# Softmax rows of the first row block scaled on VectorE, the first weights loaded in four pieces, the last row blocks apart, and new orders in a transformer-like kernel

## The chip, the cores and the metric

The kernel runs on one Trainium2 chip, the same program on its 8 cores, each on 2 of the 16 sequences; the cores exchange nothing. The time is that of the slowest core in device microseconds, a median over runs.

## The reference

Per sequence of 256 rows by 256 columns, all in float32:

```python
x = x + attention(layernorm(x))     # 16 query heads, 4 key/value heads, 128 wide, causal
x = x + ffn(layernorm(x))           # down(silu(gate(x)) * up(x)), 1024 wide
x = x + rwkv_block(layernorm(x))    # time mixing over k, v, r; then channel mixing
x = x + ffn(layernorm(x))           # the same weights
# attention: q, k = rope(layernorm_per_head(q, k)); softmax(q k^T / sqrt(128) + causal mask) v; w_o
```

## The kernel before

**Data.** A core holds its 2 sequences (`x`) as 2 row blocks of 128 rows each. Every float32 product on TensorE is made of three passes of a rounded type: each operand is split in a rounded half (`_hi`, a copy, on ScalarE) and a rest (`_lo`, a subtraction, on VectorE or GpSimd), and `products` multiplies hi by hi, lo by hi and hi by lo. So each tile costs a copy and a subtraction before TensorE may have it.

**Stages.** Attention runs over 8 pairs `t` of a head group (4 query heads, 1 key, 1 value) and a sequence (`ORDER`). For a pair, `project` makes the 4 query heads of row block 0 (u=0), of row block 1 (u=1), and keys and values (u=2) in two banks in turn; VectorE takes the statistics of each (`moment`), GpSimd the root and the shift (`power`, `shift`), ScalarE normalises (`normalise`), VectorE and GpSimd share the rotary products (`first`, `second`, `rotate`), TensorE turns the result (`turnq`), and it is split in halves (`qhi`, `qlo`). `scores` follow, `maxima` on VectorE, `exps` on ScalarE, `rinv` on VectorE, then `even` on ScalarE multiplies the probabilities by the inverse sums; TensorE turns them (`turnp`, which waits for `p_ready`), they are split (`phi`, `plo`), `sums` multiplies them with the values, the result is split (`ohi`, `olo`), and `out` applies the output weights. Row block 0 attends to 128 keys, so its probabilities are 4 tiles of 128x128 in `probs[:, 0, :]`; those of row block 1 are 4 tiles of 128x256. `even` made either with one ScalarE instruction for each head.

After attention each sequence goes through the feed-forward layer (`up`, `silu`, `gate`, `hhi`, `hlo`, `down`, eight slices each), the RWKV block (`rstat`, `ryhat`, `rturn`, `rshift`, `mix`, `mixhi`, `mixlo`, `proj`, `rout`, `yadd`, `yhat`, `key`, `cr`, `val`, `gain`) and the feed-forward layer again; numbers 0 and 1 are the first pass, 2 and 3 the second. `fadd` adds a layer's output to `x`, and SyncE stores a sequence once its last `fadd` is done.

**What sets the order.** The four tables `TENSOR_ORDER`, `SCALAR_ORDER`, `GPSIMD_ORDER` and `VECTOR_ORDER` hold for each engine the stages in the order in which it executes them. A stage waits on semaphores for its inputs, and all that stands behind it on its engine waits too. Where a stage may run on VectorE or on GpSimd (`SHARED`), the table that names it decides. `warm.n` are n products of zeros on TensorE with no consumer; with `.1` they are in the RWKV part. Weight transfers are issued by SyncE in the order of its code.

**Head.** SyncE loads x of sequence 0, the identity, the first weight group (`wg_raw`, two chunks `k` of 128x768: 512 columns of query weights and 256 of key and value weights), the rotary tables, x of sequence 1, then more weights. `project` of u=0 waits for the rests of both chunks with all 768 columns.

Of the kernel before, what the change touches and what calls it, by code (L numbers as in the profile page):

```python
# [50 lines left out]
SHARED = ("wglo", "wolo", "fwlo", "rwlo", "mixlo", "orest", "klo", "hlo", "diff", "xyadd", "tables", "first",  # L51
# [39 lines left out]
def stages_of(text):  # L91
# [20 lines left out]
    down.1.5 proj.0.0 down.1.6 down.1.7 proj.0.1 proj.0.2 rturn.1.0 warm.4.1 rout.0 warm.8.1 proj.1.0 rturn.0.1
    proj.1.1 proj.1.2 key.0.0 key.0.1 key.0.2 rout.1 key.0.3 cr.0 val.0.0 rturn.1.1 val.0.1 val.0.2 val.0.3
    key.1.0 key.1.1 key.1.2 key.1.3 fturn.2 cr.1 up.2.0 up.2.1 up.2.2 val.1.0 val.1.1 up.2.3 up.2.4 val.1.2
    down.2.0 val.1.3 down.2.1 down.2.2 up.2.5 up.2.6 down.2.3 up.2.7 fturn.3 down.2.4 down.2.5 up.3.0 up.3.1
    down.2.6 up.3.2 down.2.7 up.3.3 down.3.0 down.3.1 up.3.4 down.3.2 up.3.5 up.3.6 down.3.3 up.3.7 down.3.4
# [65 lines left out]
    mixlo.1.4 fxhat.2 fxlo.2 gate.2.0 klo.1.0 gate.2.1 klo.1.2 hlo.2.0 klo.1.1 klo.1.3 hlo.2.1 gate.2.2 gate.2.3  # L182
    gate.2.4 gain.1 hlo.2.3 hlo.2.4 fstat.3 gate.2.5 fxhat.3 gate.2.6 hlo.2.5 fxlo.3 gate.2.7 hlo.2.6 gate.3.0
    hlo.2.7 gate.3.1 hlo.3.0 fadd.2 gate.3.2 hlo.3.1 gate.3.3 hlo.3.3 gate.3.4 gate.3.5 hlo.3.4 gate.3.6 hlo.3.5
    gate.3.7 hlo.3.6 hlo.3.7 fadd.3
""")


# [1103 lines left out]
```

## Time and profile before

| | us |
|---|---|
| median of 3 runs (277.04 to 277.18) | 277.04 |
| the profiled execution, whole | 277.31 |
| its span, slowest core (8 cores: 274.6 to 275.2) | 275.2 |
| TensorE busy in the span | 259.6 (94%) |
| VectorE busy | 206.9 (75%) |
| ScalarE busy | 192.6 (70%) |
| GpSimd busy | 126.2 (46%) |

The span runs from the first to the last instruction of the slowest core; the whole execution is 2.1 us more. Busy time of TensorE includes the products of zeros. The engines' shares are means over stages that have different limits, so they are read by stretches.

### The profile page before, as it was taken

To read this page: it belongs to the slowest core of one execution; us is meant where nothing else is said; L and a number is where in the kernel's file an instruction comes from. 1 tells how busy PE (TensorE), PEld (TensorE's weight loads), DVE (VectorE), ACT (ScalarE), POOL (GpSimd) and SP (SyncE) were. 2 spreads that over 40 slices of the span, in tenths; PEclk is the share of its full clock that TensorE was granted. 3 is DMA by queue.
4 is the path that set the end of the run, shared out by engine and by line. 5 is a ranking of instruction groups with operands and counts; after the bars stand their busy time and mean duration, and the time that the engine had idled before them with its cause. 6 is when DMAs were issued, how large, how long until landed. Compare 5 with 4: busy or idle time off the path is not lost.

```text
span 275.2 us, 5645 instructions; the slowest of 8 cores (274.6 to 275.2 us)
## 1 busy us (share of the span) xinstructions
PE 259.6 (94%) x1915; PEld 234.6 (85%) x1915; DVE 206.9 (75%) x643; ACT 192.6 (70%) x503; POOL 126.2 (46%) x140
## 2 busy tenths in 40 slices
PE   8959998999999999999999999999689999999993
PEld 2645787989989898998879999999569999999993
DVE  2698999998989697799684458998999884455432
ACT  1457999999899999898989975358449527234331
POOL 2148898898977969414910541125182310011100
PEclk9977999999999999999999999999999999999999
DMA  6999220000002000200493000000000000000101
GB/s 154 300 306 319 66 100 4 1 0 2 1 0 80 0 2 1 68 12 0 129 266 107 0 2 0 1 2 0 4 0 0 2 1 2 0 2 0 40 2 38
DMA packets 5292, 13.87 MB, mean 50 GB/s; under 512 B 656, under 2 KB 1936, under 8 KB 5264
## 3 DMA queue, kind: packets, MB, share of 16 engines
q1 hardware_dynamic: 5264, 13.51, 16.3%
q8 instruction: 15, 0.25, 0.4%
q14 instruction: 13, 0.11, 0.1%
HBM read 12.99 MB, written 0.52 MB: 49 GB/s over the span
## 4 chain that ended last, share of the span: by engine, by line
PE 71%; ACT 12%; DVE 10%; issue 3%; POOL 2%; ACTq 0%; POOLq 0%
PE bank L206 59%; PE bank L778 4%; PE bank L642 4%; PE bank L615 3%; ACT probs L854 3%; ACT probs L865 3%; ACT qn L832 2%; DVE q_stats L1007 1%; PE bank L573 1%; POOL m L412 1%; ACT qT_hi L808 1%; PE bank L628 1%; DVE mixf L1155 1%; DVE wg_lo L447 1%; DVE q_mv L1012 1%
## 5 line engine op out<-in xcount | busy, mean ns | idle before, releaser
L206 PE MATMUL bank<-xT_hi,fw_hi 128*128 128x256 f32 x128 | 36.5, 286 | 0.3 <-DVE xT_lo L1116 0.3
L206 PE MATMUL bank<-xT_lo,fw_hi 128*128 128x256 f32 x128 | 36.0, 281 | 0.0
L206 PE MATMUL bank<-xT_hi,fw_lo 128*128 128x256 f32 x128 | 36.0, 281 | 0.0
L832 ACT ACTIVATE qn<-bank,minus,rstd 128x128 f32<-128x128 f32 x80 | 31.1, 481 | 4.7 <-POOL minus L961 4.6
L966 POOL TENSOR_TENSOR rstd<-qve,half 128x4 f32<-128x4 f32 (+1 forms) x24 | 24.3, 1011 | 16.5 <-DVE below L1016 16.2
L1122 DVE TENSOR_TENSOR f_h<-f_h,bank 128x256 f32<-128x256 f32 x32 | 13.4, 418 | 22.8 <-ACT f_h L879 22.7
L491 POOL TENSOR_TENSOR f_h_lo<-f_h,f_h_hi 128x256 fp32r<-128x256 f32 x7 | 6.0, 862 | 51.8 <-ACT f_h_hi L884 51.8
L865 ACT ACTIVATE probs<-bank,negmax 128x128 f32<-128x128 f32 (+1 forms) x64 | 26.9, 446 | 1.8 <-DVE negmax L1081 1.7
L206 PE MATMUL bank<-wg_hi,xT_hi 128*128 128x512 f32 (+1 forms) x64 | 23.7, 371 | 1.7 <-ACT qn L832 1.7
L206 PEld LDWEIGHTS bank<-xT_hi,fw_hi 128*128 128x128 f32 x128 | 24.1, 188 | 1.1 <-DVE xT_lo L1116 1.1
L884 ACT CAST f_h_hi<-f_h 128x256 fp32r<-128x256 f32 x32 | 13.0, 407 | 16.1 <-PE bank L206 13.3
L854 ACT ACTIVATE probs<-probs,rinv 128x128 f32<-128x128 f32 (+1 forms) x64 | 24.3, 493 | 0.0
L206 PEld LDWEIGHTS bank<-xT_lo,fw_hi 128*128 128x128 f32 x128 | 24.1, 188 | 0.0
L206 PEld LDWEIGHTS bank<-xT_hi,fw_lo 128*128 128x128 f32 x128 | 24.1, 188 | 0.0
L879 ACT ACTIVATE f_h<-bank 128x256 f32<-128x256 f32 x32 | 12.3, 385 | 16.6 <-PE bank L206 14.3
L206 PE MATMUL bank<-wg_hi,xT_lo 128*128 128x512 f32 (+1 forms) x64 | 22.2, 347 | 0.0
L206 PE MATMUL bank<-wg_lo,xT_hi 128*128 128x512 f32 (+1 forms) x64 | 22.1, 345 | 0.0
L206 PE MATMUL bank<-qT_hi 128*128 128x128 f32 (+1 forms) x64 | 20.2, 316 | 0.0
L426 POOL TENSOR_TENSOR m<-qn,tabB 128x512 f32<-128x512 f32 (+1 forms) x14 | 16.9, 1210 | 5.8 <-ACT qn L832 5.8
L778 PE MATMUL bank<-idle 128*128 128x512 bf16 x59 | 17.9, 461 | 1.3 <-POOL top L982 1.3
L1007 DVE BATCH_NORM_STATS2 q_stats<-bank 128x6 f32<-128x128 f32 x80 | 18.1, 285 | 1.0 <-PE bank L206 1.0
L412 POOL TENSOR_TENSOR m<-qn,tabA 128x512 f32<-128x512 f32 x13 | 17.7, 1374 | 2.4 <-DVE tabC L395 2.4
(170 smaller groups left out, 955.0 us busy)
## 6 DMA issues: line engine op xcount, KB each, us to landing
wg_raw<-w_group SPq DMA_DIRECT2D x8, 384.0 KB, 7.6
fw_raw<-w_ffn SPq DMA_DIRECT2D x6, 512.0 KB, 15.1
rw_raw<-w_rwkv SPq DMA_DIRECT2D x6, 512.0 KB, 7.8
wo_raw<-w_out SPq DMA_DIRECT2D x4, 512.0 KB, 7.0
x<-x_in SPq DMA_DIRECT2D x2, 256.0 KB, 5.5
rope<-rope_in SPq DMA_DIRECT2D x1, 512.0 KB, 8.0
out<-x SPq DMA_DIRECT2D x2, 256.0 KB, 3.1
rw_raw<-w_rwkv SPq DMA_DIRECT2D x1, 256.0 KB, 11.4
```

The source lines that it names most:

```text
L206: mm = pe.matmul(out, lhs[a], rhs[b], start=first and n == 0, stop=last and n == 2, skip_group_check=True)
L412: eng.tensor_tensor(m1[:, u, 0:n * D].rearrange("p (h d) -> p h d", d=D), qn[:, u, 0:n * D].rearrange("p (h d) -> p h d", d=D), a, ALU.mul ...
L426: eng.tensor_tensor(o[:, :, ::-1, :], q, b, ALU.mult).then_inc(split("second", t, u)[0], 1)
L778: pe.matmul(G[0][:, :] if tail else W[:, :], idle[:, 0:P], idle[:, :], start=True, stop=True, skip_group_check=True)
L832: a = act.activation(qn[:, u, h * D:(h + 1) * D], bank[:, at:at + D], ACT.Identity, scale=rstd[:, u, h:h + 1], bias=minus[:, u, h:h + 1])
L854: a = act.activation(pr, pr, ACT.Copy, scale=rinv[:, b * REP + h:b * REP + h + 1])
L865: a = act.activation(probs[:, u, h * keys:(h + 1) * keys], bank[:, h * keys:(h + 1) * keys], ACT.Exp, bias=negmax[:, r:r + 1], accum_out=r ...
L879: act.activation(f_h[:, t % 2, :], G[t % 2][:, 0:SEQ], ACT.Silu).then_inc(silu, 1)
L884: act.copy(f_hs[0][:, d % 2, :], f_h[:, d % 2, :]).then_inc(h_hi, 1)
L966: pool.tensor_tensor(rstd[:, u, 0:n], qve[:, u, 0:n], half[:, 0:n], ALU.pow).then_inc(rstd_ready, 1)
L1007: a = dve.bn_stats(q_stats[:, u, h, :], bank[:, at:at + D])
L1122: dve.tensor_tensor(h, h, G[t % 2][:, SEQ:2 * SEQ], ALU.mult).then_inc(h_made, 1)
```

## The change

Four edits and a new order on every engine.

1. `even` keeps only row block 1. Row block 0 is scaled by `norm` on VectorE: one product of the 128x512 tile with the four inverse sums, each broadcast over 128 keys.
2. The first weight group comes in four transfers: the query columns of both chunks, then the key and value columns of both. `project` of u=0 waits for the query columns' rests alone, u=2 for `kvlo`. `kvhi` waits for both transfers of key and value columns.
3. The last `down` (layer 3) puts its two row blocks in two banks, `fadd.3` adds them apart, each as soon as it is done, and each is stored by a transfer of its own, 128x256.
4. 11 of the 22 products of zeros in front of `turnx.0` are gone.

```diff
         def wg_rest(eng, g, k):
             eng.wait_ge(wg_hi, NK * g + k + 1)
-            b = g % WG_BUFS
-            eng.tensor_tensor(wg[1][:, b, k, :], wg_raw[:, b, k, :], wg[0][:, b, k, :].bitcast(F32),
+            b, part = g % WG_BUFS, slice(0, QC if g == 0 else GW)
+            eng.tensor_tensor(wg[1][:, b, k, part], wg_raw[:, b, k, part], wg[0][:, b, k, part].bitcast(F32),
...
+                def kv_round(k, _):
+                    act.wait_ge(kv_loaded, NK * 16)
+                    act.copy(wg[0][:, 0, k, QC:GW], wg_raw[:, 0, k, QC:GW]).then_inc(kv_hi, 1)
...
-                for s in range(NSEQ):
-                    sp.wait_ge(f_added, NSEQ + s + 1)
-                    sp.dma_start(out[s].rearrange("(b p) c -> p b c", p=P), x[:, s * NB:(s + 1) * NB, :]).then_inc(stored, 16)
-                sp.wait_ge(stored, NSEQ * 16)
+                sp.wait_ge(f_added, NSEQ + 1)
+                sp.dma_start(out[0].rearrange("(b p) c -> p b c", p=P), x[:, 0:NB, :]).then_inc(stored, 16)
+                for b in range(NB):
+                    sp.wait_ge(f_added, NSEQ + b + 2)
+                    sp.dma_start(out[1, b * P:(b + 1) * P, :], x[:, NB + b, :]).then_inc(stored, 16)
...
-                def even(t, b):
-
-                    act.wait_ge(r_ready, NB * t + b + 1)
+                def even(t, _):
+
+                    act.wait_ge(r_ready, NB * t + 2)
                     for h in range(REP):
-                        pr = probs[:, 1 + h // 2, (h % 2) * SEQ:(h % 2 + 1) * SEQ] if b else probs[:, 0, h * P:(h + 1) * P]
-                        a = act.activation(pr, pr, ACT.Copy, scale=rinv[:, b * REP + h:b * REP + h + 1])
-                    a.then_inc(p_ready[b], 1)
+                        pr = probs[:, 1 + h // 2, (h % 2) * SEQ:(h % 2 + 1) * SEQ]
+                        a = act.activation(pr, pr, ACT.Copy, scale=rinv[:, REP + h:REP + h + 1])
+                    a.then_inc(p_ready[1], 1)
...
+                def norm(t, b):
+                    dve.wait_ge(r_ready, NB * t + b + 1)
+                    keys = (b + 1) * P
+                    pr = probs[:, b:2 * b + 1, :].rearrange("p u (h k) -> p (u h) k", k=keys)
+                    by = rinv[:, b * REP:(b + 1) * REP].unsqueeze(2).broadcast_to([P, REP, keys])
+                    dve.tensor_tensor(pr, pr, by, ALU.mult).then_inc(p_ready[b], 1)
...
+                    if n == LAST_FFN:
+                        for b in range(NB):
+                            dve.wait_ge(last_down, b + 1)
+                            dve.tensor_tensor(rows(n % 2, b), LAST_ACC[b], rows(n % 2, b), ALU.add).then_inc(f_added, 1)
+                        return
```

Of the tables, the rest of the diff, three places are shown.

VectorE, the head, from the statistics of the first query bank (`moment.0.0`) to the second; `wg_lo` at 128x768 is `wglo.1.0`, the rest of the second group's first chunk. Before:

```order
L1007 BN_STATS q_stats<-bank0 128x6 x4
L1010 MEMSET spare 128x1
L1012 BN_AGGR q_mv<-q_stats 128x2 x4
L1015 TENSOR_REDUCE qve<-q_mv 128x4
L1016 TENSOR_REDUCE below<-q_mv 128x4
L447 TENSOR_TENSOR wg_lo<-wg_raw,wg_hi 128x768
L1022 TENSOR_SCALAR rope<-rope 128x2x128
L1038 TENSOR_SCALAR f_xhat<-x,ln_mv,ln_rstd 128x256 x2
L1007 BN_STATS q_stats<-bank1 128x6 x4
```

After:

```order
L1039 BN_STATS q_stats<-bank0 128x6 x4
L1042 MEMSET spare 128x1
L1044 BN_AGGR q_mv<-q_stats 128x2 x4
L1047 TENSOR_REDUCE qve<-q_mv 128x4
L1048 TENSOR_REDUCE below<-q_mv 128x4
L1070 TENSOR_SCALAR f_xhat<-x,ln_mv,ln_rstd 128x256 x2
L1054 TENSOR_SCALAR rope<-rope 128x2x128
L1039 BN_STATS q_stats<-bank1 128x6 x4
```

`wglo.1.0` has gone to a later place on VectorE.

GpSimd, pairs 2 and 3; `rstd` is a root (`power`), 128x4 for a query block and 128x2 for the keys. Before, from the root of pair 3's second query block to that of its keys:

```order
L966 TENSOR_TENSOR rstd<-qve,half 128x4
L961 TENSOR_TENSOR minus<-below,rstd 128x4
L447 TENSOR_TENSOR wg_lo<-wg_raw,wg_hi 128x768
L426 TENSOR_TENSOR m2<-qn,tabB 128x4x2x64
L966 TENSOR_TENSOR rstd<-qve,half 128x2
```

After, ahead of the root of pair 2's second query block, and from ahead of pair 3's second to its keys:

```order
L446 TENSOR_TENSOR m1<-m1,m2 128x256
L467 TENSOR_TENSOR fw_lo<-fw_raw,fw_hi 128x1024
L998 TENSOR_TENSOR rstd<-qve,half 128x4
...
L446 TENSOR_TENSOR m1<-m1,m2 128x512
L452 TENSOR_TENSOR wg_lo<-wg_raw,wg_hi 128x768
L998 TENSOR_TENSOR rstd<-qve,half 128x4
L993 TENSOR_TENSOR minus<-below,rstd 128x4
L462 TENSOR_TENSOR wo_lo<-wo_raw,wo_hi 128x1024
L998 TENSOR_TENSOR rstd<-qve,half 128x2
```

Two rests of 1024 columns, `fwlo.1` and `wolo.0`, have come to GpSimd from VectorE, ahead of the root of pair 3's keys.

VectorE in the RWKV block, from the last rest of sequence 0's time mixing (`mix02_lo`, `orest.0`) to sequence 0's channel mixing (`mix00_lo`, `mixlo.0.3`). Before:

```order
L481 TENSOR_TENSOR mix02_lo<-mixf0,mix02_hi 128x256 x2
L1155 SCALAR_TENSOR_TENSOR mixf1<-yh1,cols,hT1 128x256 x4
L1194 SCALAR_TENSOR_TENSOR y0<-bank2,y0 128x512
...
L1038 TENSOR_SCALAR yh0<-y0,r_mv0,r_rstd0 128x256 x2
L1163 TENSOR_SCALAR th1<-bank3,cols 128x256 x2
L497 TENSOR_TENSOR yh0<-hT0 128x256 x2
```

After:

```order
L491 TENSOR_TENSOR mix02_lo<-mixf0,mix02_hi 128x256 x2
L1200 SCALAR_TENSOR_TENSOR mixf1<-yh1,cols,hT1 128x256 x4
L485 TENSOR_TENSOR mix10_lo<-mixf1,mix10_hi 128x256 x2
L1239 SCALAR_TENSOR_TENSOR y0<-bank2,y0 128x512
...
L1070 TENSOR_SCALAR yh0<-y0,r_mv0,r_rstd0 128x256 x2
L1208 TENSOR_SCALAR th1<-bank3,cols 128x256 x2
L485 TENSOR_TENSOR mix12_lo<-mixf1,mix12_hi 128x256 x2
L507 TENSOR_TENSOR yh0<-hT0 128x256 x2
```

Two rests of sequence 1 (`mixlo.1.0`, `mixlo.1.2`), which GpSimd made, stand in VectorE's row now. On TensorE `proj.1.1` has moved ahead of the second `rturn` of sequence 0, and the 4 and 8 products of zeros around `rout.0` have changed places.

## Rows read from the trace of the kernel before

**Rows 1.** Page, busy time of each engine; answer on cores, core, span, granted clock

```profile
PE 259.6 (94%) x1915; PEld 234.6 (85%) x1915; DVE 206.9 (75%) x643; ACT 192.6 (70%) x503; POOL 126.2 (46%) x140
```

```profile
core 6: 275.0 us, clock 1.000
core 7: 275.2 us, clock 0.988
```

**Rows 2.** Windows: stretch, its length, then busy us of each engine, granted clock

```profile
13.10:27.80 14.70, 11.27 (x48) 7.39 (x47) 13.55 (x62) 9.81 (x20) 9.31 (x11) 0.77 0.98 309
27.80:62.10 34.30, 32.30 (x223) 27.66 (x221) 32.30 (x125) 33.56 (x98) 30.66 (x33) 1.00 0.09 32
...
134.00:145.00 11.00, 9.94 (x73) 8.66 (x72) 8.59 (x21) 9.68 (x29) 4.23 (x3) 1.00 0.93 260
...
191.00:208.00 17.00, 13.40 (x99) 11.15 (x99) 15.10 (x47) 9.52 (x24) 8.16 (x11) 1.00 0.01 1
208.00:271.40 63.40, 63.02 (x528) 62.23 (x526) 36.73 (x96) 27.64 (x63) 7.00 (x9) 1.00 0.02 5
```

**Rows 3.** Timeline of VectorE in the head: start, length, instruction, idle before

```profile
11.50 0.42 DVE L1027 BATCH_NORM_STATS2 ln_stats<-x 128x6 f32<-128x256 f32 x1 [0.34 <-issue]
...
13.14 0.89 DVE L1007 BATCH_NORM_STATS2 q_stats<-bank 128x6 f32<-128x128 f32 x4 [0.40 <-PE bank L206]
...
14.63 0.95 DVE L447 TENSOR_TENSOR wg_lo<-wg_raw,wg_hi 128x768 fp32r<-128x768 f32 x1
```

**Rows 4.** Chain that ended last, in the stretch of the first pairs

```profile
43.61 1.17 ACT probs L854 x4
```

```profile
59.04 3.06 ACT probs L854 x8
62.10 0.04 issue
62.14 1.53 PE bank L642 x12
```

**Rows 5.** Timelines: VectorE and ScalarE around the first scaled probabilities

```profile
42.84 0.68 DVE L412 TENSOR_TENSOR m<-qn,tabA 128x512 f32<-128x512 f32 x1
43.44 1.01 DVE L1053 TENSOR_TENSOR qT_lo<-bank,qT_hi 128x512 fp32r<-128x512 f32 x2
```

```profile
47.48 1.79 ACT L854 ACTIVATE probs<-probs,rinv 128x256 f32<-128x256 f32 x4
```

**Rows 6.** Groups of instructions on GpSimd by line and shape; the mean is the second number

```profile
L412 POOL TENSOR_TENSOR m<-qn,tabA 128x512 f32<-128x512 f32 x13 | 17.7, 1374 | 2.4 <-DVE tabC L395 2.4
...
L457 POOL TENSOR_TENSOR fw_lo<-fw_raw,fw_hi 128x1024 fp32r<-128x1024 f32 x4 | 9.5, 2386 | 0.0
```

**Rows 7.** Timelines of GpSimd and VectorE where both read tiles of SBUF

```profile
62.91 1.29 POOL L441 TENSOR_TENSOR m<-m 128x512 f32<-128x512 f32 x1
```

```profile
63.34 1.40 DVE L441 TENSOR_TENSOR m<-m 128x512 f32<-128x512 f32 x1
```

**Rows 8.** Chain that ended last, near the end of attention

```profile
134.16 2.91 ACT probs L854 x8
```

**Rows 9.** Chain that ended last, in the RWKV block

```profile
198.12 2.14 DVE mixf L1155 x4
...
203.80 0.68 PE bank L573 x4
...
207.66 9.97 PE bank L206 x84
```

**Rows 10.** The end: the last of the chain; transfers with KB and us to landing

```profile
271.36 0.69 DVE x L1126
```

```profile
out<-x SPq DMA_DIRECT2D x2, 256.0 KB, 3.1
...
ident<-ident_in SPq DMA_DIRECT2D x1, 64.0 KB, 2.3
```

More of the change, by code:

```diff
@@ L49 @@
 NT = len(ORDER)
-SHARED = ("wglo", "wolo", "fwlo", "rwlo", "mixlo", "orest", "klo", "hlo", "diff", "xyadd", "tables", "first",
+SHARED = ("kvlo", "wglo", "wolo", "fwlo", "rwlo", "mixlo", "orest", "klo", "hlo", "diff", "xyadd", "tables", "first",
           "second", "biased", "rotate")
@@ L112 @@
[L112 to L116, printed above, removed]
+    warm.11 turnx.0 warm.2 warm.9 project.0.0 project.0.1 warm.5 turnx.1 project.0.2 project.1.0 warm.7
@@ L155 @@
[L155 to L156 removed]
+    lnroot.0 lnroot.1 power.0.0 shift.0.0 kvlo.0 power.0.1 shift.0.1 power.0.2 shift.0.2 first.0.0 power.1.0
+    shift.1.0 rotate.0.1 power.1.1 shift.1.1 rotate.0.2 first.1.1 power.1.2 shift.1.2 second.1.1 first.1.0
+    second.1.2 power.2.0 shift.2.0 rotate.1.2 fwlo.1 power.2.1 shift.2.1 second.2.0 power.2.2 first.2.1
@@ L157 @@
+    second.6.0 shift.6.2 power.7.0 first.6.1 shift.7.0 rotate.6.0 rotate.6.1 power.7.1 shift.7.1 first.7.0
+    second.7.0 wolo.3 power.7.2 shift.7.2 second.7.2 first.7.2 rotate.7.2 fwlo.0 fwlo.4 froot.0 hlo.0.0 fwlo.5
+    hlo.0.3 rwlo.0 froot.1 hlo.0.7 rwlo.4 rroot.0.0 rroot.0.1 hlo.1.7 rwlo.5 rroot.1.0 rroot.1.1 mixlo.1.1
+    yroot.0 klo.0.1 yroot.1 froot.2 klo.1.3 hlo.2.0 hlo.2.3 froot.3 hlo.2.7 hlo.2.6 hlo.3.2 hlo.3.5
 """)
 VECTOR_ORDER = stages_of("""
-    lnstat.0 lnx.0 wglo.0.0 wglo.0.1 xlo.0 lnstat.1 moment.0.0 wglo.1.0 scaled lnx.1 moment.0.1 tables.1
@@ L160 @@
-    tables.0 second.0.0 moment.0.2 xlo.1 vlo.0 rotate.0.0 second.0.1 moment.1.0 second.0.2 first.0.2 moment.1.1
-    qlo.0.0 fwlo.1 qlo.0.1 qlo.0.2 wglo.1.1 moment.1.2 maxima.0.0 second.1.1 vlo.1 moment.2.0 maxima.0.1
-    rinv.0.0 maxima.0.2 first.1.2 rotate.1.1 moment.2.1 qlo.1.0 first.2.0 qlo.1.1 qlo.1.2 moment.2.2 rinv.0.1
-    wglo.2.0 second.2.1 maxima.1.0 plo.0.0 vlo.2 moment.3.0 maxima.1.1 first.2.2 olo.0.0 plo.0.1 moment.3.1
-    plo.0.2 rotate.2.2 second.3.0 rinv.1.0 qlo.2.0 maxima.1.2 qlo.2.1 moment.3.2 rinv.1.1 qlo.2.2 wolo.0 olo.0.1
@@ L185 @@
-    gate.3.7 hlo.3.6 hlo.3.7 fadd.3
+    lnstat.0 lnx.0 xlo.0 wglo.0.0 wglo.0.1 kvlo.1 lnstat.1 moment.0.0 lnx.1 scaled moment.0.1 tables.1 xlo.1
+    tables.0 moment.0.2 vlo.0 second.0.0 moment.1.0 first.0.1 rotate.0.0 second.0.1 moment.1.1 second.0.2
+    wglo.1.0 first.0.2 wglo.1.1 qlo.0.0 second.1.0 moment.1.2 qlo.0.1 qlo.0.2 vlo.1 moment.2.0 maxima.0.0
+    rotate.1.1 maxima.0.1 rotate.1.0 first.1.2 wglo.2.0 moment.2.1 rinv.0.0 maxima.0.2 qlo.1.0 qlo.1.1 norm.0.0
+    rinv.0.1 qlo.1.2 moment.2.2 first.2.0 second.2.1 vlo.2 plo.0.0 maxima.1.0 moment.3.0 maxima.1.1 second.2.2
@@ new lines @@
+    maxima.4.0 olo.2.1 maxima.4.1 plo.3.0 moment.6.0 plo.3.1 first.5.1 second.5.1 rotate.5.1 moment.6.1 plo.3.2
+    olo.3.0 maxima.4.2 rinv.4.0 add.2 first.5.2 norm.4.0 qlo.5.0 rinv.4.1 qlo.5.1 moment.6.2 qlo.5.2 vlo.6
+    plo.4.0 olo.3.1 second.6.1 moment.7.0 first.6.0 first.6.2 maxima.5.0 plo.4.1 second.6.2 add.3 plo.4.2
+    maxima.5.1 maxima.5.2 olo.4.0 moment.7.1 rinv.5.0 qlo.6.0 norm.5.0 rotate.6.2 olo.4.1 fwlo.3 rinv.5.1
+    qlo.6.1 rotate.7.0 qlo.6.2 plo.5.0 moment.7.2 plo.5.1 plo.5.2 vlo.7 maxima.6.0 second.7.1 olo.5.0 first.7.1
@@ L584, in project @@
                             pe.wait_ge(*split("wglo", g, k))
+                    if g == 0 and u == 2:
+                        for k in range(NK):
+                            pe.wait_ge(*split("kvlo", k))
                     for b in ((u,) if u < 2 else range(NB)):
```

176 lines of the change are left out of this document (97 added, 79 removed).

## The prediction

> **What bounds the kernel now.** I read the page's busy times first, then the windows, and only then the chain. TensorE is busy for 259.6 of 275.2 us [rows 1], so the question is where it is not. The windows [rows 2] split the span in kinds. From 208.0 to 271.4 TensorE misses 0.4 us of 63.4: there nothing but less TensorE work would help, and the change removes none there. From 27.8 to 62.1 it is idle for 2.0 us, and the modelled ends of matmuls hide more (its weight loads are busy for 27.7 of 34.3), while ScalarE works 33.6 us of 34.3, VectorE 32.3 and GpSimd 30.7: all three are nearly full, ScalarE most. The chain there is a string of ScalarE and VectorE instructions that ends in eight products of `even` from 59.04 to 62.10, upon which TensorE turns the probabilities at 62.14 [rows 4]. From 134 to 145 TensorE is idle for 1.1 us, with the same eight products in the chain [rows 8]. From 191 to 208 it is idle for 3.6 us, beside products of zeros, while the chain runs over VectorE, which is busy for 15.1 of 17.0 us [rows 2, 9].
>
> **The front, up to 62.1 us.** The start first. VectorE takes the statistics of x of sequence 1 at 11.50, as that transfer lands, and those of the first query bank at 13.14, as TensorE has it [rows 3]. With the rest of x made ahead of the weights' rests, and these for 512 columns only, TensorE can begin about 0.6 us sooner; but the transfer still lands at about 11.5, its own statistics take some 1.1 us, and the change keeps them ahead. So the first `moment` starts at about 12.6: a gain of 0.5 (bounds 0 and 0.6). Less than that if the key and value columns land late, since `kvhi` waits for both and the second query chunk's copy is queued behind it on ScalarE.
>
> The 11 products of zeros are priced at 0. They hide the clock, and the clock hides nothing here: core 7 has a mean granted clock of 0.77, so between its levels of 1.2 and 2.4 GHz, from 13.1 to 27.8 [rows 2], and 0.988 over the whole, core 6 has 1.000 throughout, and their spans are 275.2 and 275.0 us [rows 1]. So a stretch at the low level costs at most 0.2.
>
> VectorE then loses `wglo.1.0` (0.95 [rows 3]) from between the first two `moment`s; it comes back later, ahead of pair 2, so it is no saving in sum. Counted by the tables from the first `moment` to that of pair 3's keys, VectorE gives up one rest of 1024 columns (1.1, twice a 512-wide step), two products of 512, one of 256 and a reciprocal, and gets four products of 512 (one is `norm.0.0`) and two of 256. A 512-wide one takes 0.60 from start to start (42.84 to 43.44 [rows 5]), a 256-wide one about 0.33. Sum: +3.06 - 2.75 = +0.3. VectorE is idle for 1.15 and 2.0 us in the two windows, 3.1 together [rows 2]. ScalarE is relieved: four products of 128x128 take 1.17 [rows 4], two groups of them up to 62.1 make 2.3, and one weight copy moves behind. Much of VectorE's idle time is waiting for halves that ScalarE makes; I let half of it go, 1.6 (bounds 0 and 3.1). So the keys of pair 3 are measured 0.5 - 0.3 + 1.6 = 1.8 sooner. From there to the end of the second `even` the new order puts `norm.1.0` and a few steps ahead of the reciprocal (0.5 more than before), and then four products of 128x256, 1.8 [rows 5]. That `even` ends about 1.3 sooner. TensorE has also `project.4.1` ahead of this wait now, which stood behind it: six matmuls of 512 columns, about 1.4 us of work. It needs GpSimd's root for pair 3's keys in time, so I count half, 0.7. **Front: -2.0**, with bounds +1.5 (rival 2) and -4.1.
>
> **The middle, 62.1 to 191.** Six more groups leave ScalarE for VectorE, 1.17 against 0.60 each. TensorE is the full engine here, so most is worth nothing. The exception is at 134.16: eight products, 2.91 [rows 8], of which four stay (1.8 at most). That is 1.1 shorter, and TensorE was idle for 1.1 in this window [rows 2]. VectorE does `norm` earlier, but carries 4.8 us more there (eight times 0.60); it was busy for 8.6 of 11.0. **-0.7** (bounds 0 and -1.1). In the passes of the feed-forward layer more rests of `f_h` go to GpSimd and others come back; two slots cover them, and the windows leave only 0.4 us to lose or win: 0.
>
> **The RWKV block, 191 to 208.** The path runs over VectorE: four products of `mix` 198.12 to 200.26, `yadd.0`, its statistics, a root, `yhat`, TensorE's turn at 203.80, the shifted tile, `mix.0.3`, and at 207.66 TensorE starts on work that has no gap afterwards [rows 9]. Now `mixlo.1.0` stands ahead of `yadd.0` and `mixlo.1.2` ahead of the difference that follows the turn, each two subtractions of 0.33, so 0.66 and 0.66, on VectorE, where they were GpSimd's. Against that `proj.1.0` is ready about 0.4 sooner, and `proj.1.1` fills the wait for the turn; but TensorE's work is the same, and what starts at 207.66 hangs on the lengthened path. The second 0.66 falls partly in the wait for ScalarE's shifted tile. **+0.7** (bounds -0.4 and +1.3).
>
> **The end.** The last `fadd` is 0.69 for 512 columns, starts at 271.36, and the store lands 3.1 us after its issue, for 256 KB [rows 10]. With the blocks apart the second one's addition is 256 wide, 0.42 by the same rate, so 0.27 sooner. Its store is 128 KB. Between 64 KB (2.3) and 256 KB (3.1) [rows 10] a straight line gives 2.6, 0.5 less. SyncE issues the two stores one behind the other, at some 0.4 each; the first begins about 0.4 sooner than the second may, so up to 0.2 is lost in the queue. **-0.5** (bounds -0.1 and -0.8). The Trainium skill ("DMA: Bandwidth & Descriptors", the section on the anatomy of one DMA) gives a fixed part of about 2.0 us and 436 GB/s; by that 128 KB fewer save 0.3 instead of 0.5, and the end's sum would be -0.3.
>
> **Sum.** -2.0 - 0.7 + 0.7 - 0.5 = -2.5. The profiled execution's span of 275.2 becomes 272.7, its 277.31 becomes 274.8; the median of the runs is 0.27 lower, so 274.5.
>
> **Rivals.** (1) The relief of ScalarE is worth nothing in the front. Then the half of VectorE's idle time stays, and `project.4.1` waits as long as it did. For it: VectorE was 94% busy there [rows 2] and gets more. Against it: the chain's last 3.06 us before 62.1 are ScalarE's own. The front gives 0 to -0.5; sum -0.5 to -1.0; 276.3 with a spread to 277.4, mostly within 0.2%.
>
> (2) GpSimd becomes the bound in the front. It gets `fwlo.1` and `wolo.0` (2.4 each), one 512-wide and one 256-wide product and `kvlo.0` (1.3, 0.7, 0.7), and gives four 512-wide and one 256-wide: +1.7 by 1.3 for a 512-wide step (1.37 on the mean) and 2.39 for a rest of 1024 [rows 6]. It was busy for 30.7 of 34.3 us [rows 2]. And it loses time to VectorE: VectorE's addition at 63.34 took 1.40 beside a GpSimd addition of 62.91 to 64.20, where its width asks for 0.68 [rows 7, 5]. Each `norm` reads two tiles of SBUF too and can wait, or hold GpSimd up, by 0.7; two of them make 1.4. If GpSimd has less than 3 us of idle time to give up in the front, its roots come later than now, and `normalise`, `turnq` and `scores` behind them: +1.7 and up to +1.4 more, less the 0.5 at the start and up to 1 of idle time, so +1.5 in the front, and with +0.7 and -0.5, and nothing in the middle, +1.7: 278.7. The Trainium skill ("SBUF — State Buffer", the section on who interferes with whom) says that a VectorE instruction with two SBUF inputs and a GpSimd instruction that reads SBUF exclude each other for the whole instruction; by that rule all eight products are exposed. The trace agrees in this one pair of rows, but one and the same product at 42.84 took 0.68, unhindered.
>
> (3) The three engines give up all their idle time in the front, and the RWKV block loses nothing: -4.1 - 1.1 - 0.5 and a little, but not all at once; about -4.6: 272.4.
>
> **Chances.** Forecast (274.5, spread 273 to 276.3) 0.58; rival 1 0.16; rival 2 0.17; rival 3 0.09. About 0.2%, 0.55 us, is what a measurement of this kernel can tell from no change: 276.5 to 277.6. Faster: 0.58 + 0.09 + a third of rival 1 = 0.72. Same: 0.12. Slower: rival 2 nearly whole, 0.16. The range leaves out half of rival 3 and most of rival 2: 272.5 to 277.5.
>
> **What will show it.** Right: `probs<-probs,rinv` on VectorE at about 0.60 to 0.68 in the mean; the second `even` ends at 60.5 to 61; the first window of TensorE's solid work starts 2 us sooner; the turn of 203.80 comes less early than the stages ahead of it; store of 128 KB in about 2.6. Wrong: the new product above 1.0 in the mean, or GpSimd's additions longer and busier than VectorE from 27 to 60 (rival 2); VectorE without idle time and `even` ending past 61.5 (rival 1); a TensorE clock at the low level longer than before with a path that now hangs on TensorE; the second weight copy waiting for key columns past 10 us.

## The result, and the profile after

The changed kernel takes 273.44 us (273.38 to 273.75, 4 runs) against 277.11 us (277.04 to 277.29, 4 runs) before: a ratio of 0.9869 (0.9852 to 0.9886), so 3.6 us faster. The forecast was 274.5. The time is that of the slowest of 8 cores, whose start varies by a microsecond from core to core; where kernels lie closer than that, the text below also uses the median of the spans of all cores in all executions, in short the core median: 271.0 here. Some executions in which one die ran at a lower clock throughout are left out.

The page after, its busy times and the chain's shares by engine:

```profile
PE 256.3 (94%) x1904; PEld 232.9 (86%) x1904; DVE 211.3 (78%) x656; ACT 183.4 (68%) x473; POOL 129.9 (48%) x138
...
PE 72%; DVE 9%; POOL 6%; ACT 4%; DMA 3%; issue 3%; SPq 2%; ACTq 0%; POOLq 0%; DVEq 0%
```

Against [rows 1] ScalarE has lost 9.2 us, VectorE has gained 4.4 and GpSimd 3.7. The windows after, with the bounds of [rows 2] set earlier by the lead at each; columns as there, but with the whole stretch from 62.1 to 191 in the third:

```profile
12.90:26.90 14.00, 11.30 (x55) 7.93 (x53) 13.62 (x65) 8.89 (x18) 8.15 (x12) 0.88 0.99 301
26.90:59.90 33.00, 30.40 (x216) 26.40 (x215) 31.47 (x117) 31.46 (x91) 31.93 (x33) 1.00 0.13 46
59.90:188.60 128.70, 128.30 (x983) 120.72 (x981) 109.68 (x311) 101.28 (x276) 73.77 (x69) 1.00 0.13 36
188.60:205.00 16.40, 13.42 (x96) 10.80 (x95) 15.21 (x50) 9.42 (x23) 5.50 (x6) 1.00 0.01 1
```

In the second window ScalarE is no longer the fullest engine: 31.5 of 33.0 us where it was 33.6 of 34.3 [rows 2]; GpSimd now is, with 31.9. VectorE's idle time in the first two windows has fallen from 3.15 us to 1.9. In the third TensorE misses 0.4 us of 128.7. In the chain after, the string of ScalarE's instructions of [rows 4] is gone:

```profile
41.24 1.29 DVE qT_lo L1085 x2
42.53 0.61 DVE probs L1128
43.14 0.04 issue
43.19 0.65 PE bank L663 x4
...
58.81 0.44 PE bank L663 x4
59.25 2.75 PE bank L207 x12
62.00 0.87 PE bank L663 x8
62.88 1.19 PE bank L207 x10
```

The first probabilities are turned at 43.19, not at 44.8 (the end of the four products in [rows 4]), and from there on the chain is TensorE alone. At 62.00 only row block 1 of pair 1 is left to turn; row block 0 (0.44) and a projection (half of the 2.75) are already done, which stood behind 62.14 [rows 4]. So 62.14 - 62.00 + 0.44 + 1.4 = 2.0 us are gained by then. Counted by the columns of matmuls done, without the zeros, the slowest core after is 1.9 us ahead of the slowest before at 62.14, 2.0 at 143 (on the way it swings between 1.8 and 2.9, as the orders differ) and 2.6 at 191. The solid stretch starts 2.8 us sooner (207.66 [rows 9] against 204.88), the last matmul ends 3.1 sooner (271.32 against 268.24), and the span is 3.8 shorter.

The scaled probabilities, from the groups by line and shape of the kernel after (count, busy us, mean ns):

```profile
L886 ACT ACTIVATE probs<-probs,rinv 128x256 f32<-128x256 f32 x32 | 14.0, 539 | 0.0
...
L1128 DVE TENSOR_TENSOR probs<-probs,rinv 128x512 f32<-128x512 f32 x8 | 6.3, 784 | 0.1
```

One `norm` takes 0.68 unhindered, and five of the eight do within 0.02. The last two stand beside GpSimd's rests of 1024 columns and take 0.88 and 1.24. The chain near the end of attention holds a wait that before did not have:

```profile
120.95 1.60 ACT probs L886 x4
122.56 0.95 ACT wo_hi L827
...
123.58 2.39 POOL wo_lo L462
125.96 0.65 POOL rstd L998
...
131.41 0.44 PE bank L636 x2
```

The root of pair 7's keys stands behind the rest `wolo.3` on GpSimd, and TensorE's queue behind that.

In the RWKV block the chain holds one of the two rests that came to VectorE, then the turn and the start of the solid stretch:

```profile
196.86 0.76 DVE mix_lo L485 x2
...
201.03 0.68 PE bank L591 x4
...
204.88 10.12 PE bank L207 x84
```

The stores of the run after, KB each and us from issue to landing:

```profile
out<-x SPq DMA_DIRECT2D x1, 256.0 KB, 2.6
out<-x SPq DMA_DIRECT2D x2, 128.0 KB, 2.2
```

### The profile page after: what moved, and what is told of

It reads as the page before. It is cut to its first block, busy times and chain, and to the rows that moved or that the text cites. A ratio compares the mean times of both kernels' runs of the same rounds, so it can differ in the third digit from the quotient of the medians.

```text
span 271.3 us, 5602 instructions; the slowest of 8 cores (270.7 to 271.4 us)
## 1 busy us (share of the span) xinstructions
PE 256.3 (94%) x1904; PEld 232.9 (86%) x1904; DVE 211.3 (78%) x656; ACT 183.4 (68%) x473; POOL 129.9 (48%) x138
## 4 chain that ended last, share of the span: by engine, by line
PE 72%; DVE 9%; POOL 6%; ACT 4%; DMA 3%; issue 3%; SPq 2%; ACTq 0%; POOLq 0%; DVEq 0%
PE bank L207 62%; PE bank L636 4%; PE bank L663 4%; DMA low<-bf_in 3%; POOL rstd L998 1%; PE bank L591 1%; POOL m L417 1%; DVE q_stats L1039 1%; ACT qn L864 1%; PE bank L649 1%; POOL wo_lo L462 1%; POOL m L431 1%; SPq L533 1%; ACT probs L886 1%; DVE q_mv L1044 1%
## 5 line engine op out<-in xcount | busy, mean ns | idle before, releaser
L501 POOL TENSOR_TENSOR f_h_lo<-f_h,f_h_hi 128x256 fp32r<-128x256 f32 x10 | 7.3, 736 | 58.8 <-ACT f_h_hi L916 58.8
L916 ACT CAST f_h_hi<-f_h 128x256 fp32r<-128x256 f32 x32 | 12.9, 407 | 13.0 <-PE bank L207 9.6
L207 PE MATMUL bank<-fw_hi,f_h_hi 128*128 128x256 f32 x64 | 18.6, 290 | 0.3 <-DVE f_h_lo L501 0.3
L446 POOL TENSOR_TENSOR m<-m 128x512 f32<-128x512 f32 (+1 forms) x15 | 17.5, 1168 | 2.2 <-DVE m L417 1.7
L207 PE MATMUL bank<-wo_hi,oT_hi 128*128 128x256 f32 x64 | 18.4, 288 | 0.0
L207 PEld LDWEIGHTS bank<-wg_hi,xT_hi 128*128 128x128 f32 x64 | 12.5, 196 | 6.8 <-ACT qn L864 4.0
```

Of the source, the lines that this page charges most:

```text
L207: mm = pe.matmul(out, lhs[a], rhs[b], start=first and n == 0, stop=last and n == 2, skip_group_check=True)
L446: eng.tensor_tensor(m1[:, u, 0:n], m1[:, u, 0:n], m2[:, u, 0:n], ALU.add).then_inc(split("rotate", t, u)[0], 1)
L501: eng.tensor_tensor(f_hs[1][:, d % 2, :], f_h[:, d % 2, :], f_hs[0][:, d % 2, :].bitcast(F32), ALU.subtract).then_inc(split("hlo", n, d)[0 ...
L916: act.copy(f_hs[0][:, d % 2, :], f_h[:, d % 2, :]).then_inc(h_hi, 1)
```

## Experiments

Every kernel computes all of the reference. A ratio is to the kernel before on the same chip.

### Which part pays: norm, or the orders

First each without the other. Row block 0 back on ScalarE in the new orders:

```diff
-                def even(t, _):
+                def even(t, b):
-                    act.wait_ge(r_ready, NB * t + 2)
+                    act.wait_ge(r_ready, NB * t + b + 1)
                     for h in range(REP):
-                        pr = probs[:, 1 + h // 2, (h % 2) * SEQ:(h % 2 + 1) * SEQ]
+                        pr = probs[:, 1 + h // 2, (h % 2) * SEQ:(h % 2 + 1) * SEQ] if b else probs[:, 0, h * P:(h + 1) * P]
...
-    normalise.2.1 phi.0.0 vhi.2 even.0.0 normalise.2.2
+    even.0.0 qhi.1.2 normalise.2.1 phi.0.0 vhi.2 even.0.1 normalise.2.2
```

> The changed kernel with one part undone: row block 0 of the probabilities is scaled by ScalarE again, four instructions of 128x128 for each pair, placed two stages ahead of the half that needs it (phi); VectorE's norm is gone, all orders are otherwise those of the changed kernel. Theory A (relief of ScalarE in the front is what pays): the front's gain of about 2.1 us and the middle's 0.8 are mostly lost, four ScalarE instructions (1.17) return to a ScalarE that is nearly full up to 62 us; 275.5 (275 to 276.5). Theory B (the new orders pay, who scales is nothing): 273.4, within 0.4. Theory C (with this order the four instructions stand in the chain in every pair): slower than the kernel before, 277.5 or more.

Measured: 281.41 us, ratio 1.0132 (1.010 to 1.0163): about 8 us slower than the changed kernel and slower than the kernel before. Theory C. Its chain:

```profile
41.35 1.06 ACT probs L896 x4
42.41 0.85 ACT probs L885 x3
...
43.42 0.41 ACT qT_hi L839
...
43.86 0.43 DVE qT_lo L1084
```

The exponentials, the returned products (L885), a half and its rest stand in a row, and TensorE's scores wait at the end of it. Was it my place for them? In the next run they stand one stage later:

```diff
-    even.0.0 qhi.1.2 normalise.2.1 phi.0.0
+    qhi.1.2 even.0.0 normalise.2.1 phi.0.0
```

> The run with row block 0 back on ScalarE (281.4, ratio 1.013) with these four instructions one stage nearer to the half that needs them, so that a query half, a key's copy or a normalisation goes first. Theory A (ScalarE is simply too full with them in this order, wherever they stand): 280 to 282.5, ratio 1.009 to 1.018. Theory B (it was my place for them that cost the time): 277 or less, ratio below 1.0.

Measured: 288.29 us, ratio 1.0376 (1.0359 to 1.0393). Worse by another 7 us, beyond what either theory gave. In pair 2 the move does more than these lines show: it puts row block 0 behind the four products of row block 1 (`even.2.1 even.2.0`), and all eight stand in a row ahead of TensorE's turn at 79.08:

```profile
76.08 2.94 ACT L885 ACTIVATE probs<-probs,rinv 128x256 f32<-128x256 f32 x8
```

(Four of the eight are 128x128.) In the run before this one the turn starts on the first four. By matmuls done, the slowest core of this run loses 4.7 us against that of the one before between 68 and 84 us, of 5.6 in all; that pair was not tested by itself. So the place matters by several us with the load unchanged. These two places bound the orders without `norm` from above only: a third may be better.

Now `norm` alone, right behind its reciprocal in the orders of before:

```diff
-    rinv.2.0 rinv.2.1 qlo.3.0
+    rinv.2.0 norm.2.0 rinv.2.1 qlo.3.0
```

> The kernel before with one part of the change alone: row block 0 scaled on VectorE by norm, placed right behind the reciprocal that it needs, all else and all orders as before. Theory A (relief of ScalarE pays even in the old order): 275.5 to 276, 1.1 to 1.6 less than before; the 8 products that end at 62.10 are four. Theory B (it pays only with the new orders, since VectorE is as full as ScalarE up to 62 us): 277.1, within 0.5. Theory C (VectorE and GpSimd shut each other out of SBUF, VectorE becomes the bound): 278 or more.

Measured: 285.24 us, ratio 1.0281 (1.0256 to 1.0306). Theory C. Two of the eight products were shut out for most of a long GpSimd instruction (2.29 and 2.92 us). Here is the second, on VectorE, and then GpSimd's row:

```profile
72.42 0.17 DVE L1089 RECIPROCAL rinv<-rowsum 128x4 f32<-128x4 f32 x1
72.63 2.92 DVE L1096 TENSOR_TENSOR probs<-probs,rinv 128x512 f32<-128x512 f32 x1
75.47 0.17 DVE L1089 RECIPROCAL rinv<-rowsum 128x4 f32<-128x4 f32 x1
...
72.64 2.37 POOL L452 TENSOR_TENSOR wo_lo<-wo_raw,wo_hi 128x1024 fp32r<-128x1024 f32 x1
74.96 1.73 POOL L412 TENSOR_TENSOR m<-qn,tabA 128x512 f32<-128x512 f32 x1
```

The product starts at the seam of two rests on GpSimd (one of 768 columns ends at 72.68, the one shown starts at 72.64), ends 0.54 after the end of the second, and the chain goes through it; GpSimd's next one (1.73 where it takes 1.29) waited in its turn. In sum the eight took 10.0 us, 4.5 more than eight times 0.68. To see whether this makes the time, the two hit products were moved, each a few places down, and nothing else:

```diff
-    rinv.1.0 norm.1.0 qlo.2.0 maxima.1.2 qlo.2.1 moment.3.2
+    rinv.1.0 qlo.2.0 maxima.1.2 qlo.2.1 norm.1.0 moment.3.2
...
-    rinv.2.0 norm.2.0 rinv.2.1 qlo.3.0 qlo.3.1 qlo.3.2 moment.4.2
+    rinv.2.0 rinv.2.1 qlo.3.0 qlo.3.1 qlo.3.2 norm.2.0 moment.4.2
```

> The run of norm alone in the old order (285.2, ratio 1.028), with norm.1.0 and norm.2.0 moved a few places down VectorE's order: norm.1.0 behind qlo.2.1, norm.2.0 behind qlo.3.2. These are the two products that were shut out for 1.6 and 2.2 us, beside GpSimd's rests of 768 and 1024 columns; now the instructions that read a bank stand beside these rests, which are not held up. Same instructions, same order on all other engines. Theory A (what made the old order slow with norm is mainly VectorE standing still behind a product that is shut out): the keys and queries behind it come 2 to 3 us sooner, 281 to 283 (ratio 1.013 to 1.02). Theory B (it is VectorE's added work of eight times 0.6 and later norms): 285, ratio 1.025 or more.

Measured: 280.7 us, ratio 1.0121 (1.0107 to 1.0134): 4.4 us less by the ratios, for two moves. Theory A, and a little better than its range. Beside the same rest on GpSimd there now stand instructions that read a bank, and they are not held up; the moved product itself still is, for the rest's last 0.9 us:

```profile
71.39 1.62 DVE L1053 TENSOR_TENSOR qT_lo<-bank,qT_hi 128x512 fp32r<-128x512 f32 x3
72.93 1.47 DVE L1096 TENSOR_TENSOR probs<-probs,rinv 128x512 f32<-128x512 f32 x1
...
71.44 2.41 POOL L452 TENSOR_TENSOR wo_lo<-wo_raw,wo_hi 128x1024 fp32r<-128x1024 f32 x1
```

The first moved product takes 0.68, this one 1.47, so the eight take 6.9 us instead of 10.0: 3.1 less. By matmuls done, the run with the hits falls behind this one by 1.7 us between 52 and 60 us and by 4.4 between 68 and 76, where the hits are, wins 1.1 back by 84 and loses nothing behind that. The moves also let the halves behind each product go 0.6 sooner, hit or not; how much of the 4.4 us is owed to that was not tested.

What is left, 3.4 us over the kernel before, is VectorE's added work in an order that gives nothing back for it, with the hit that is left (argued, not tested by itself).

I also tried a form that reads one tile of SBUF instead of two:

```diff
-                    dve.tensor_tensor(pr, pr, by, ALU.mult).then_inc(p_ready[b], 1)
+                    for h in range(REP):
+                        pr = probs[:, 0, h * P:(h + 1) * P]
+                        a = dve.tensor_scalar(pr, pr, rinv[:, h:h + 1], None, ALU.mult)
+                    a.then_inc(p_ready[b], 1)
```

> The kernel before with row block 0 scaled on VectorE at the same places as in the run of norm alone in the old order (285.2), but by four instructions of 128x128 with a scalar for each row instead of one product of 128x512 with a broadcast tile: one tile of SBUF is read instead of two. Unhindered they are longer, about 4 times 0.27 = 1.1 against 0.68. Theory A (in the old order the product was shut out by GpSimd's long instructions, up to 2.92 us where GpSimd's rest took 2.37, 4.5 us in all beyond eight times 0.68, and this is what made it slow): none of them above 1.3, and 280 to 282.5. Theory B (it was only VectorE's added work and the place in its order): with 3.3 us more of work on VectorE than there, 286 to 288. Theory C (a scalar form is shut out just as well): 285 to 288 with instructions above 2 us in the trace.

Measured: 291.3 us, ratio 1.051 (1.0446 to 1.0575), above all three. Theory C's mechanism: the scalar form is shut out just as well, here for 3.47 us beside two GpSimd instructions (and 4.09 in the next pair), where four of them take 0.88 unhindered:

```profile
56.03 3.47 DVE L1096 TENSOR_SCALAR probs<-probs,rinv 128x128 f32<-128x128 f32 x4
...
55.93 1.84 POOL L447 TENSOR_TENSOR wg_lo<-wg_raw,wg_hi 128x768 fp32r<-128x768 f32 x1
57.76 1.26 POOL L426 TENSOR_TENSOR m<-qn,tabB 128x512 f32<-128x512 f32 x1
```

and in the groups by line and shape, all 32 (14.3 us busy, where eight times 0.88 is 7.0):

```profile
L1096 DVE TENSOR_SCALAR probs<-probs,rinv 128x128 f32<-128x128 f32 x32 | 14.3, 508 | 0.3
```

The Trainium skill ("SBUF — State Buffer", the section on who interferes with whom) names `tensor_scalar` among the operations that can contend with GpSimd, and a product with both inputs in SBUF beside a GpSimd instruction that reads SBUF. The runs agree with it on both forms (3.47 us instead of 0.88, 2.92 instead of 0.68), and my theory A for this run had it wrong.

### An attempt to better it

The new wait behind `wolo.3` looked like half a microsecond for the taking. First the other move of this attempt alone, on ScalarE in the head:

```diff
-    wghi.0.0 xhi.0 kvhi.0 kvhi.1 wghi.0.1 wghi.1.0
+    wghi.0.0 xhi.0 wghi.0.1 kvhi.0 kvhi.1 wghi.1.0
```

> The changed kernel with one move on ScalarE: the two copies of the key and value columns (kvhi) stand behind the second query chunk's copy (wghi.0.1) and no longer ahead of it. In the control's slowest core that copy waited for the key columns' transfer, which landed at 9.4 us, and the first statistics came at 13.7 against 12.4 to 12.8 on the others. Theory A (the wait decides on some core in most executions): 0.3 to 0.6 less, a ratio of 0.984 to 0.9855. Theory B (x of sequence 1 sets the start anyway): no change, 0.986 to 0.987.

Measured: 274.09 us, ratio 0.987 (0.9855 to 0.9885), core median 270.9: no change, theory B. The slowest core shows what that theory says. There x of sequence 1 is measured from 13.01 on, and the first query bank only behind it:

```profile
13.01 0.08 DVE ln_stats L1059
...
14.16 0.49 DVE q_stats L1039 x2
```

Then with it:

```diff
-    second.7.0 wolo.3 power.7.2 shift.7.2
+    second.7.0 power.7.2 shift.7.2 wolo.3
```

> As the run before, and GpSimd's last rest of the output weights (wolo.3, 2.39 us) moved behind the root and the shift of pair 7's keys, where the changed kernel's chain ran from 121.7 to 132.3 us over ScalarE and GpSimd. Theory A (the new wait in the changed kernel costs some 0.5 us of TensorE there): 0.4 to 0.8 less than the run before. Theory B (TensorE's work hides it, it is made up by 140 us): the same as the run before.

Measured: 275.0 us, ratio 0.9915 (0.9901 to 0.9929), core median 272.45: by the ratios 1.2 us slower, by core medians 1.55, which no theory had. The root did come sooner (124.4 where the chain above has 126.0), but behind it everything shifted, and `norm.6.0`, a place in another engine's row, met GpSimd's two rests of `fw_lo` squarely. This kernel, VectorE and then GpSimd:

```profile
132.58 2.37 DVE L1128 TENSOR_TENSOR probs<-probs,rinv 128x512 f32<-128x512 f32 x1
...
132.01 5.17 POOL L467 TENSOR_TENSOR fw_lo<-fw_raw,fw_hi 128x1024 fp32r<-128x1024 f32 x2
```

and the changed kernel as it is, in its run as the control:

```profile
131.81 0.88 DVE L1128 TENSOR_TENSOR probs<-probs,rinv 128x512 f32<-128x512 f32 x1
...
132.09 5.20 POOL L467 TENSOR_TENSOR fw_lo<-fw_raw,fw_hi 128x1024 fp32r<-128x1024 f32 x2
```

There `norm.6.0` starts 0.3 us before `fw_lo` and goes first; here it starts 0.6 after it and waits. The chain of this run goes over VectorE, through `norm.6.0`, from 131.3 to 138.5 us, where the changed kernel's goes over TensorE. The wait behind `wolo.3` is real, and the order around it is sound all the same. No version beat the changed kernel.

### The smaller parts, against a control

> The changed kernel itself, as a control on the same chip as the next three. All theories: 273.4 (273.0 to 274.0), a ratio of 0.987.

Measured: 273.83 us, ratio 0.9851 (0.9829 to 0.9874); core median 270.85, 4.15 below that of before on this chip. In its slowest core, 271.8 us against 270.4 to 271.4 of the others, the chain of the head shows why the start scatters:

```profile
3.16 6.25 DMA wg_raw<-w_group
...
9.43 0.71 ACT wg_hi L823 x2
10.14 0.53 ACT wg_hi L819
```

The key and value columns land at 9.4 us and the second query chunk's copy (L819) queues behind their copies (L823).

**The zeros.** The 11 products of zeros back ahead of `turnx.0`:

```diff
-    warm.11 turnx.0
+    warm.11 warm.11 turnx.0
```

> The changed kernel with the 11 products of zeros put back in front of turnx.0. Theory A (the clock decides nothing, as the prediction priced it, and the turn of x is not held up): 273.4, within 0.3. Theory B (TensorE starts no later, and the granted clock falls later or not at all, so the stretch up to 25 us gets faster now that the path hangs on TensorE): 0.3 to 1 less. Theory C (the 11 products delay turnx.0, which now comes earlier): first projection and first moment 0.5 to 1.0 later, 273.9 to 274.4.

Measured: 274.01 us, ratio 0.9872 (0.9856 to 0.9888); core median 271.5, 0.65 above the control's, though the intervals of the ratios overlap. Theory C:

```profile
1.32 7.82 PE bank L805 x22
9.13 0.45 PE bank L591 x4
```

22 of them run from 1.32 to 9.1 us and x is turned behind them; in the control the turn starts at 6.5. Over the cores it starts at 8.0 to 9.1 here and at 6.1 to 7.0 there. The first statistics come at 12.9 to 13.9 us, against 12.4 to 12.8 (and 13.7 on one core) in the control.

**The first weights** in two whole chunks again:

```diff
-            b, part = g % WG_BUFS, slice(0, QC if g == 0 else GW)
+            b, part = g % WG_BUFS, slice(0, GW)
...
-    wghi.0.0 xhi.0 kvhi.0 kvhi.1 wghi.0.1
+    wghi.0.0 xhi.0 wghi.0.1
```

> The changed kernel with the first weights loaded in two whole chunks of 768 columns again, each with one copy and one rest; kvhi and kvlo are gone. Theory A: TensorE begins some 0.9 later, but the first statistics hang on x of sequence 1 (its statistics stand at 11.75 to 12.9) so that only 0.3 to 0.5 comes through: 273.8. Theory B (the whole lead of 1.0 us at the first projection is what the later lead contains): 274.4. Theory C (the time is made up in the engines' idle time behind it): 273.4.

Measured: 274.78 us, ratio 0.9893 (0.9869 to 0.9918); core median 271.6, 3.1 below before, where the control is 4.15 and the first run of the changed kernel about 3.8 below. So 0.7 to 1.0, between theories A and B. The first statistics stand at 12.8 to 13.6 us.

**The end** joined again:

```diff
-                for b in range(NB):
-                    sp.wait_ge(f_added, NSEQ + b + 2)
-                    sp.dma_start(out[1, b * P:(b + 1) * P, :], x[:, NB + b, :]).then_inc(stored, 16)
...
-                        o = LAST_ACC[b] if n == LAST_FFN else ACC[:, b * HID:(b + 1) * HID]
```

> The changed kernel with its end undone: both last row blocks in one bank, one addition of 512 columns, one store of 256 KB. Theory A: the last addition is 0.27 longer and the store lands about 0.4 later, less the queue's loss: 273.9 (+0.3 to +0.6), all of it behind the last matmul. Theory B (two stores queue behind each other and give the gain back): 273.4, no change.

Measured: 274.48 us, ratio 0.988 (0.9854 to 0.9906); core median 271.5, 3.2 below before, so 0.6 to 0.95 for the end. The interval doesn't part theory A from B, but the traces of all cores do: from the end of the last matmul to the end of the span it is 3.3 to 3.9 us over the eight cores of this run (median 3.5), and 2.7 to 3.2 in the runs that keep the end apart (medians 2.8 to 3.1). So theory A, with 0.4 to 0.7 for the end.

**The two rests in the RWKV block** on GpSimd again:

```diff
-    orest.0 mix.1.0 mix.1.1 mixlo.1.0 yadd.0 mix.1.2 yhat.0 floor.1 mixlo.1.2 diff.0.1
+    orest.0 mix.1.0 mix.1.1 yadd.0 mix.1.2 yhat.0 floor.1 diff.0.1
...
-    rroot.1.0 rroot.1.1 mixlo.1.1 yroot.0 klo.0.1 yroot.1
+    rroot.1.0 mixlo.1.0 mixlo.1.1 yroot.0 rroot.1.1 mixlo.1.2 klo.0.1 yroot.1
```

> The changed kernel with the two rests of the RWKV block that came to VectorE (mixlo.1.0 ahead of yadd.0, mixlo.1.2 ahead of the difference) put back on GpSimd, where the kernel before had them. Theory A (the prediction's step: each stands in VectorE's path and costs about 0.66): RWKV 0.7 to 1.3 shorter, 272.3 to 272.9. Theory B (GpSimd's rests shut VectorE's products of mix and the additions out of SBUF, as the kernel before showed with 2.14 us for four products against 1.67 now, and the second rest sits in a wait): no gain, 273.4 to 274.2, and the four products of mix take 2.0 us or more again.

Measured: 273.5 and 273.8 us, ratio 0.9857 (0.9836 to 0.9878); core median 271.1, the control's 270.85. Theory B. VectorE and GpSimd of this run:

```profile
195.61 2.15 DVE L1200 SCALAR_TENSOR_TENSOR mixf<-yh,cols,hT 128x256 f32<-128x256 f32 x4
...
196.61 3.14 POOL L485 TENSOR_TENSOR mix_lo<-mixf,mix_hi 128x256 fp32r<-128x256 f32 x4 [4.43 <-ACT mix_hi L936]
```

and the kernel after, VectorE:

```profile
195.27 1.67 DVE L1200 SCALAR_TENSOR_TENSOR mixf<-yh,cols,hT 128x256 f32<-128x256 f32 x4
196.86 0.76 DVE L485 TENSOR_TENSOR mix_lo<-mixf,mix_hi 128x256 fp32r<-128x256 f32 x2
```

With the rest on GpSimd the last two of the four products wait for it: 2.15 us, as in [rows 9], where the same four took 2.14. With the rest on VectorE they take 1.67, behind a gap of 0.2. From sequence 0's `r_ve` to the solid stretch it is 14.1 us in the control (191.58 to 205.66) and 14.0 in this run (191.14 to 205.16). Which engine makes the two rests is worth nothing that these runs can tell.

## Why the prediction was right, and where it was not

**The sum** was 1.1 us short: 2.5 forecast, 3.6 measured, within the range. By stretches the slowest cores gained 1.9 to 2.0 in the front, 0.6 to 0.7 in the middle, 0.2 in the RWKV block, 0.3 in the feed-forward layer behind it and 0.75 at the end, 3.8 in all. The largest miss is the RWKV block's, 0.9.

**The front (-2.0): the size held, its parts did not.** The second `even` was to end about 1.3 us sooner, at 60.5 to 61; it starts at 59.86 and takes 1.78, so it ends at 61.6, 0.5 sooner. That is past 61.5, one half of the sign named for rival 1; the other half, a VectorE without idle time, didn't show. VectorE's idle time in the two windows fell by 1.2 us and not by the 1.6 that I had let go. On the other hand the projection that had moved ahead of it, of which I counted half (0.7), came in whole (1.4), and so did a turn of 0.44 that the split into two producers allows and that I had not counted. Two errors cancelled, and the sum of 2.0 is right by luck. Nor does the split into 0.5 for the start and the rest for ScalarE's relief hold: undoing the zeros and undoing the first weights cost 0.65 and 0.7 to 1.0 us, so the start holds more than the 0.5. How what is left divides between `norm` and the new orders no run shows.

**The zeros, priced at 0: wrong.** The argument asked only what the clock cost and not how long the zeros hold TensorE. With all 22 in the changed kernel the turn of x waits until 8.0 to 9.1; taking 11 out is worth 0.65 by core medians. The clock's part doesn't show against it: the stretch from 16 to 25 us was granted 0.62 before and 0.81 after on the slowest cores, between the levels of 1.2 and 2.4 GHz.

**The start (0.5):** first statistics 13.14 [rows 3] to 12.90 on the slowest cores, 13.05 to 12.7 at the median of 8, so 0.2 to 0.35 at that point, held by x of sequence 1 as argued; at the second query bank the lead is 1.0 (16.34 to 15.33), as VectorE is spared `wglo.1.0`. The second weight copy waited past 10 us, a sign named against the forecast, on one core of eight in the control (10.1) and on none in the run after.

**Rival 2, which I gave 0.17, did not come true in the changed kernel, but its mechanism decides in the variants with `norm`.** Moving the two hit products is worth 4.4 us, and one hit stands in the chain of the attempt that lost 1.2; the two runs with row block 0 on ScalarE are slow for another reason. Part of the rival is in the changed kernel too: GpSimd is busier than VectorE from 27 to 60 us (31.9 against 31.5), a sign that the prediction named for it, and the products take 0.78 in the mean, not 0.60 to 0.68. What the prediction missed is that the hits can be avoided by order alone. In the changed kernel six of the eight products meet small GpSimd instructions or nothing, and the excess over 0.68 is 0.8 us in all. The forecast took 0.60 for each, and priced what stands beside it only in the rival.

**Rival 1** (the relief of ScalarE is worth nothing, the front gives 0 to -0.5) misses by its number: the front gave 2.0. Whether the relief itself pays stays open. With these instructions back on ScalarE 8 to 15 us are lost, far more than the whole change brought, since the new orders are made for engines without them. An edit undone in an order made for it measures the misfit, not the edit's worth. And `norm` in the old orders, with one hit left, loses 3.4. Only both together were seen to gain.

**The middle (-0.7):** by matmuls done the lead grows from 1.9 or 2.0 to 2.6 us at 191, so 0.6 or 0.7. Which step gives it was not tested. The eight ScalarE products at 134.16 [rows 8] are gone from the chain; four at 120.95 and the rest `wolo.3` took part of it.

**The RWKV block (+0.7) is the step that failed:** from `r_ve` to the solid stretch it was 14.30 before (193.36 to 207.66) and is 14.08 after (190.80 to 204.88), -0.2. I charged VectorE 0.66 for `mixlo.1.0` and credited nothing, though [rows 9] had four products at 2.14 that take 1.67 alone: the same rest on GpSimd already cost VectorE 0.5 by shutting it out. From the first of the four products to `yadd.0` it is 2.14 before (198.12 to 200.26) and 2.34 after (195.27 to 197.61), rest and all: +0.2 and not +0.66. From the turn to the solid stretch it is 3.86 before (203.80 to 207.66) and 3.85 after (201.03 to 204.88), so the second rest cost nothing: it fell in the wait for ScalarE, as the prediction said it might. The turn came 2.8 sooner and `r_ve` 2.6, so the turn was not the less early of the two, as the prediction had named for a sign.

**The stretch from 208 us to the last matmul (0):** 63.66 us before and 63.36 after, -0.3, of unknown cause.

**The end (-0.5):** 3.90 us from the end of the last matmul to the end of the span before, 3.15 after, -0.75 on the slowest cores, and 0.4 to 0.7 by the experiment. The price of the store came out by luck. The 3.1 us of [rows 10] is the middle of two stores of 256 KB, sequence 0's with 3.5 and the last one with 2.75; the last of 128 KB took 2.24 after, 0.5 less, as priced. The figures that the prediction quotes from the Trainium skill stand there for transfers issued by GpSimd, and these are SyncE's; the 0.3 worked out from them is the least that the cores show (below).

## What to carry to other kernels

Before a product of SBUF tiles goes to VectorE, look at what GpSimd executes at that moment: beside a root the product takes 0.7 us, at the start of a rest of 1024 columns 2.9, and moving two such products behind instructions that read a bank got back 4.4 us of 285. Products of zeros can become the limit when the work behind them comes sooner, so ask how long they hold their engine, not only what they do for the clock. And when an edit comes with new orders, undo it only to see the mechanism; the difference it makes there is not its worth.

## What the runs showed of the hardware that I had not expected

- A scalar multiply on VectorE (SBUF to SBUF, 128x128, four in 0.88 us unhindered) is shut out by GpSimd just as a two-tile product is: four took 3.47 and 4.09 us.
- In one pair of rows being shut out is a matter of who starts first: a product that starts 0.3 us before GpSimd's rest takes 0.88, one that starts 0.6 us behind it 2.37. Beside GpSimd's roots of 128x4 and 128x2 a product takes 0.68 to 0.70.
- A store of 128 KB lands sooner than one of 256 KB on every core. The last store of 128 KB took 1.9 to 2.2 us in the run after, where the one of 256 KB took 2.3 to 2.7; in the control 1.8 to 2.1 against 2.2 to 2.8. On one and the same core the difference is 0.3 to 0.65. Two stores of one size can differ more: in the kernel before sequence 0's took 3.5 to 4.4 and the last one 2.5 to 2.8.
- The start differs from core to core within one execution: first statistics at 12.4 to 13.7 us in the control, at 12.0 to 14.2 in the run with the copies moved. The late core was held by the key and value columns in the one (landed at 9.4) and by x of sequence 1 in the other (measured from 13.01).
